# A transformer layer on eight cores: a prelude that keeps the value projection on chip, VectorE alone in the first normalization, and three raw buffers for the weight pieces

**Trace summary.** How to read it: one execution, slowest core, us unless ns; L and a number is a source line. 1 busy time by engine, 2 the same in 40 slices (tenths; PEclk the granted TensorE clock), 3 DMA queues, 4 the chain that set the end, 5 groups by cost and what they waited for, 6 DMA issues and landing times.

```text
span 2250.8 us, 43160 instructions; the slowest of 8 cores (2223.3 to 2250.8 us)
## 1 busy us (share of the span) xinstructions
PE 1787.7 (79%) x15432; PEld 906.5 (40%) x15432; DVE 1200.9 (53%) x1914; ACT 1329.0 (59%) x1398; POOL 386.9 (17%) x452
## 2 busy tenths in 40 slices
PE   2458588567677668898989888898998889878997
PEld 0123133233344334444444444444444444434443
DVE  4352388477655675555433555544255554436673
ACT  2333356667677656677778766777877677631110
POOL 2132356122222321001101110110110011010000
PEclk8688799555555579899986999998699999869999
DMA  9969988456677761032241043233103223402324
GB/s 199 184 71 144 220 261 261 141 173 216 200 222 234 254 188 57 25 119 71 83 118 37 25 126 88 76 103 118 37 25 118 86 71 117 118 1 71 99 85 140
DMA packets 114934, 280.15 MB, mean 124 GB/s; under 512 B 12840, under 2 KB 49960, under 8 KB 106280
## 3 DMA queue, kind: packets, MB, share of 16 engines
q1 hardware_dynamic: 78840, 149.46, 23.7%
q0 software_dynamic: 35888, 127.93, 21.2%
HBM read 271.00 MB, written 25.23 MB: 132 GB/s over the span
## 4 chain that ended last, share of the span: by engine, by line
PE 45%; DMA 18%; DVE 17%; issue 11%; POOL 4%; ACT 3%; DVEq 1%; SPq 1%; POOLq 0%; ACTq 0%
PE pv L805 7%; PE pm L805 7%; PE pvz L791 7%; DMA wfp<-wd 5%; PE pm L819 5%; PE pb L771 4%; DMA qd<-qo 3%; PE pb L805 3%; DMA wmb<-wmod 2%; DMA kd<-qo 2%; DMA wfp<-wu 2%; ACT eB L968 2%; POOL yr L601 2%; DMA wds<-wdq 2%; PE pv L819 1%
## 5 line engine op out<-in xcount | busy, mean ns | idle before, releaser
L966 ACT ACTIVATE eA<-pb,mneg 128x1024 bf16<-128x1024 f32 x512 | 571.6, 1116 | 398.2 <-PE pb L772 389.6
L968 ACT ACTIVATE eB<-pb,mneg 128x1024 bf16<-128x1024 f32 x512 | 567.9, 1109 | 34.2 <-PE pb L778 34.0
L791 PE MATMUL pvz<-vv,eA 128*128 128x65 bf16 x4096 | 252.8, 214 | 103.9 <-DVE nrm L1181 103.4
L791 PEld LDWEIGHTS pvz<-vv,eA 128*128 128x128 bf16 x4096 | 208.4, 110 | 263.8 <-issue 210.7
L771 PE MATMUL pb<-qq,kk 32*128 32x512 bf16 x512 | 238.4, 466 | 44.7 <-ACT eA L966 12.7
L777 PE MATMUL pb<-qq,kk 32*128 32x512 bf16 x512 | 238.8, 466 | 33.6 <-ACT eB L968 33.2
L791 PE MATMUL pvz<-vv,eB 128*128 128x65 bf16 x4096 | 254.5, 214 | 0.0
L778 PE MATMUL pb<-qq,kk 32*128 32x512 bf16 x512 | 242.4, 473 | 0.0
L772 PE MATMUL pb<-qq,kk 32*128 32x512 bf16 x512 | 242.2, 473 | 0.0
L589 POOL TENSOR_TENSOR dif<-nrm 128x256 f32<-128x256 f32 x64 | 54.4, 849 | 950.5 <-DVE nrm L1181 950.5
L791 PEld LDWEIGHTS pvz<-vv,eB 128*128 128x128 bf16 x4096 | 202.3, 112 | 0.0
(11 more groups left out here) (232 smaller groups left out, 2799.1 us busy)
## 6 DMA issues: line engine op xcount, KB each, us to landing
wds<-wdq SPq DMA_DIRECT2D x128, 512.0 KB, 4.1
wfp<-wd POOLq DMA_DIRECT2D x32, 1024.0 KB, 7.7
vv<-vd SPq DMA_DIRECT2D x64, 260.0 KB, 3.8
xt<-wg POOLq DMA_DIRECT2D x16, 1024.0 KB, 9.7
xt<-wu POOLq DMA_DIRECT2D x16, 1024.0 KB, 8.4
kk<-kd SPq DMA_DIRECT2D x128, 128.0 KB, 2.8
wfp<-wg POOLq DMA_DIRECT2D x16, 1024.0 KB, 5.9
wfp<-wu POOLq DMA_DIRECT2D x16, 1024.0 KB, 6.6
```

The costliest lines, as they stand in the source:

```text
L791: ins = t.matmul(pvz[:, o:o + VW], e[:, 512 * h + 128 * c:512 * h + 128 * (c + 1)], va, start=(j == 0 and h == 0 and c == 0), stop=(j == 7 ...
L966: s_.activation(eA[s % 2][:], pb0[:], AF.Exp, scale=float(SCAL), bias=mneg[:, 2 * p:2 * p + 1]).then_inc(sm("exp_a"), 1)
L968: s_.activation(eB[s % 2][:], pb1[:], AF.Exp, scale=float(SCAL), bias=mneg[:, 2 * p + 1:2 * p + 2]).then_inc(sm("exp_b"), 1)
```

**Timings so far.**

| what | value |
|---|---|
| median of 3 runs | 2247.22 us (2245.7 to 2251.97) |
| the profiled execution | 2251.85 us |
| its span, slowest core | 2250.8 us (cores 2223.3 to 2250.8) |
| TensorE busy | 1787.7 us (79%) |
| ScalarE busy | 1329.0 us (59%) |
| VectorE busy | 1200.9 us (53%) |
| GpSimd busy | 386.9 us (17%) |
| chain that ended last | PE 45%, DMA 18%, DVE 17%, issue 11%, POOL 4% |

**Reference program.**

```python
mod = (_silu(L0_c) @ L0_wmod).reshape(L0_c.shape[0], 6, 1, -1)
sa, ca, ga, sb, cb, gb = (mod[:, 0], mod[:, 1], mod[:, 2], mod[:, 3], mod[:, 4], mod[:, 5])
ga = (2 * (ga >= 0) - 1) * jnp.maximum(jnp.abs(ga), 0.25)
gb = (2 * (gb >= 0) - 1) * jnp.maximum(jnp.abs(gb), 0.25)
h = _layernorm(x, axis=-1) * (1 + ca) + sa
x = x + ga * _L0_attn_ref(h, ...)
h = _layernorm(x, axis=-1) * (1 + cb) + sb
x = x + gb * _L0_ffn_ref(h, ...)
# attention: q, k = rope(h @ Wq), rope(h @ Wk); v = h @ Wv
#   w = softmax(q1 k1^T / sqrt(32)) - lam * softmax(q2 k2^T / sqrt(32))
#   out = rmsnorm(w @ v) * subln_g * (1 - LAMBDA_INIT) @ Wo
# feed-forward: every weight is quantized to -1, 0, 1 times mean(|w|), every activation row to 8 bits
gate = jax.nn.silu(_bitlinear(x, w_gate)); up = _bitlinear(x, w_up)
return _bitlinear(gate * up, w_down)
```

**Patch.** The start: the condition vector and the lambda vectors come in two transfers and go first, tokens next, constants behind them, the rotary tables after the last statistics. The value projection is kept in one buffer (`vall`) and stored in four contiguous pieces among the query stores. VectorE normalizes all eight chunks; GpSimd none. The blocks of the modulation matrix get more buffers (two in the space of `wB`), and their products move: four into the value stage, four into the query and key stage. ScalarE interleaves affine steps and value copies. The gate rows are computed between rotary steps, not at step 9 of the attention. The first load of the attention waits only for the stores that it reads. In the first query tile there are three raw buffers in place of two, the 68 pieces are put at other steps, output-projection pieces come after the sums, and the matmuls that turn an attention result (`AT`) come 6 steps behind their pair, not 3.

```diff
+AT_AFTER0 = 6
+NWO, NWC, NRAW = 4, 68, 3
+def _weight_steps():
+    out, s = [], 4
+    while len(out) < NWC:
+        n = len(out)
+        if 32 <= n < 52:
+            slots = (0, 2, 3, 5, 6)
+        elif s >= 130:
+            slots = (2, 6)
+        else:
+            slots = (0, 3, 5) if s % 16 < 8 else (0, 2, 4, 6)
+        if s % 8 in slots:
+            out.append(s)
+        s += 1
+    return out
...
-            return None if d is None else max(d, duo_end(t) + AT_AFTER)
+            return None if d is None else max(d, duo_end(t) + (AT_AFTER0 if t < NDUO - 1 else AT_AFTER))
...
     def wstep(n):
-        return 4 + 2 * n
+        return WSTEP[n]
...
-    MOD_AT = {4: 4, 8: 5, 13: 6, 18: 7, 22: 8, 26: 9}
+    MOD_AT = {10: 4, 15: 5, 26: 6, 31: 7}
+    MOD_QK = {10: 8, 20: 9, 30: 10, 40: 11}
...
+        load_tokens(2)
+        load_tokens(3)
+        y.wait_ge(sm("ln_vec"), 64)
+        y.wait_ge(sm("stat_mm"), 32)
+        y.dma_start(costab[:], ap("costab")).then_inc(sm("tab_in"), 16)
+        y.dma_start(sintab[:], ap("sintab")).then_inc(sm("tab_in"), 16)
+        def store_v(g):
+            y.dma_start(bass.AP(dr["vd"], 4 * g * 128 * NKC * VW, [[NKC * VW, 128], [128 * NKC * VW, 4], [1, NKC * VW]]),
+                        vall[:, 4 * g * NKC * VW:4 * (g + 1) * NKC * VW].rearrange("p (n c) -> p n c", n=4)).then_inc(sm("v_stored"), 16)
...
+            if m in (8, 16, 24, 32):
+                if m == 8:
+                    y.wait_ge(sm("v_copied"), 32)
+                    y.wait_ge(sm("ones_set"), 2)
+                store_v(m // 8 - 1)
-        for i in range(4):
-            y.wait_ge(sm(f"qk_stored{i}"), 256)
-        for i in range(2):
-            y.wait_ge(sm(f"v_stored{i}"), 32)
-        y.wait_ge(sm("qk_mm"), 64)
-        y.wait_ge(sm("modrow_set"), 8)
...
+            if n < 2:
+                y.wait_ge(sm("v_stored"), 64)
+                for i in range(4):
+                    y.wait_ge(sm(f"qk_stored{i}"), 16 * ((15, 14, 14, 14)[i] if n == 0 else 16))
...
         load_mod(2)
         load_mod(3)
         load_square(wA[:], "wv", "wv_in")
+        load_mod(4)
+        load_mod(5)
+        g.wait_ge(sm("mod_mm"), 4)
...
         g.wait_ge(sm("v_mm"), 32)
         load_square(wA[:], "wk", "wk_in")
-        load_mod(10)
-        load_mod(11)
...
+            if m in (2, 12, 22, 32):
+                load_mod(8 + m // 10)
...
         def load_w(n):
-            if n >= 2:
-                g.wait_ge(sm("w_used"), n - 1)
+            if n >= NRAW:
+                g.wait_ge(sm("w_used"), n - NRAW + 1)
...
-            for ci in range(5):
+            for ci in range(NCH):
                 v.tensor_tensor(x[:, tok(ci)], x[:, tok(ci)], mean1[ts % 2][:], ALU.subtract).then_inc(ln, 1)
...
         for m in range(64):
             ts, ps = (m // 8) % 4, bankQ[m % 4]
+            if m >= 44 and m % 2 == 0:
+                gate_row((m - 44) // 10, (m - 44) // 2 % 5)
...
-            if s == 9:
-                gates()
```

More of the change, by code:

```diff
@@ L93, in build_nc @@
     dr["wd"] = nc.dram_tensor("wd", [INNER, D], F32, kind="ExternalInput")
-    dr["cvec"] = nc.dram_tensor("cvec", [D, 1], F32, kind="ExternalInput")
-    for n in ("lq1", "lk1", "lq2", "lk2"):
-        dr[n] = nc.dram_tensor(n, [1, HD], F32, kind="ExternalInput")
+    dr["cvec"] = nc.dram_tensor("cvec", [128, 8], F32, kind="ExternalInput")
+    dr["lqk"] = nc.dram_tensor("lqk", [1, 4 * HD], F32, kind="ExternalInput")
     dr["subg"] = nc.dram_tensor("subg", [128, 1], F32, kind="ExternalInput")
@@ L252, in _emit @@
     lrow = at(base, "lrow", [1, HD], F32)
-    lqs = [at(base, f"lqs{i}", [1, HD], F32) for i in range(4)]
+    lq4 = at(base, "lq4", [1, 4 * HD], F32)
+    lqs = [lq4[:, HD * i:HD * (i + 1)] for i in range(4)]
     subgs = at(base, "subgs", [128, 1], F32)
@@ L283, in _emit @@
     sqb = [at(sp_, f"sqb{i}", [128, QT], BF16) for i in range(2)]
[L284 to L288, removed]
+    sl = ExitStack()
+    mean1 = [at(sl, f"mean1_{i}", [128, QT], F32) for i in range(2)]
+    rs1 = [at(sl, f"rs1_{i}", [128, QT], F32) for i in range(2)]
+    msq1 = at(sl, "msq1", [128, QT], F32)
+    xb = [at(sl, f"xb{i}", [128, QT], BF16) for i in range(4)]
+    xs = [at(sl, f"xs{i}", [128, QT], BF16) for i in range(4)]
+    sl.close()
+    st_ = ExitStack()
+    costab = at(st_, "s_costab", [128, S], F32)
+    sintab = at(st_, "s_sintab", [128, S], F32)
+    st_.close()
     sp_.close()
@@ L306, in _emit @@
     attnq = [at(sa, f"attnq{i}", [128, QT], BF16) for i in range(NCH)]
-    x2 = [at(sa, f"x2_{i}", [128, D], F32) for i in range(NX2)]
+    x2 = [at(sa, f"x2_{i}", [128, D], F32) for i in range(NX2 - 1)]
+    sw_ = ExitStack()
+    wqn = [at(sw_, f"wqn{i}", [128, 2048], FP8) for i in range(2)]
+    sw_.close()
+    x2 = x2 + [at(sa, f"x2_{NX2 - 1}", [128, D], F32)]
     hb = at(sa, "hb", [128, D], F32)
@@ L328, in _emit @@
     wur = at(sa, "wur", [128, 8 * INNER], FP8)
-    wds = [at(sa, f"wds{i}", [128, 4096], FP8) for i in range(NWD)]
[L331 to L335, removed]
+    sw_ = ExitStack()
+    wfp = [at(sw_, f"wfp{i}", [128, 2048], F32) for i in range(NRAW)]
+    wgt = at(sw_, "wgt", [128, 2048], BF16)
+    sw_.close()
+    pT = [at(sa, f"pT{i}", [128, NIC * 128], BF16) for i in range(2)]
+    wds = [at(sa, f"wds{i}", [128, 4096], FP8) for i in range(NWD)]
     pr = [at(sa, f"pr{i}", [128, 512], F32) for i in range(NPR)]
-    pT = [at(sa, f"pT{i}", [128, NIC * 128], BF16) for i in range(2)]
     sa.close()
@@ L398, in wpiece, with wd_turn @@
             return "tern", n
-        if n < 36:
-            return "wo", n - 32
-        return ("sum", n - 4) if n < 52 else ("tern", n - 20)
+        if n < 48:
+            return "sum", n
+        return ("wo", n - 48) if n < 52 else ("tern", n - 20)
     def wstep(n):
-        return 4 + 2 * n
+        return WSTEP[n]
+    def wd_turn(c):
+        i = c % 16
+        return 2 * i if i < 8 else 2 * (i - 8) + 1
     def wchunk_src(c):
@@ L415, in wd_dst, with load_tokens @@
     def wd_dst(c):
-        i = c % 16
+        i = wd_turn(c)
         return bass.AP(dr["wdq"], (4 * (i % 2) + i // 4) * 128 * INNER + 2048 * (i // 2 % 2), [[INNER, 128], [1, 2048]])
-    MOD_AT = {4: 4, 8: 5, 13: 6, 18: 7, 22: 8, 26: 9}
+    MOD_AT = {10: 4, 15: 5, 26: 6, 31: 7}
+    MOD_QK = {10: 8, 20: 9, 30: 10, 40: 11}
+    mod_dst = lambda b: wB[:, 4096 * (b % 2):4096 * (b % 2 + 1)] if b in (2, 3) else wmb[b % 2][:]
     rows = [garow, shrow, cprow, gbrow]
     def sp_program(y):
+        y.dma_start(cvecs[:], ap("cvec")).then_inc(sm("c_in"), 16)
+        y.dma_start(lq4[:], ap("lqk")).then_inc(sm("c_in"), 16)
+        def load_tokens(ts):
+            if ts >= 2:
+                y.wait_ge(sm("h_set"), 8 * (ts - 1))
+            y.dma_start(xt[ts % 2][:].rearrange("p (c t) -> p c t", c=8),
+                        bass.AP(dr["x"], QT * ts, [[S, 128], [128 * S, 8], [1, QT]])).then_inc(sm(f"x_in{ts % 2}"), 16)
+        load_tokens(0)
+        load_tokens(1)
@@ L477, in load_x @@
                 y.wait_ge(sm(f"out_stored{t % NX2}"), 32 * (t // NX2))
-            if t == 1:
-                y.wait_ge(sm("gates_set"), 2)
+            if t == NX2 - 1:
+                for i in range(2):
+                    y.wait_ge(sm(f"wq_stored{i}"), 16 * 8)
             y.dma_start(x2[t % NX2][:], ap("xtok")[128 * t:128 * (t + 1), :]).then_inc(sm(f"x2_in{t % NX2}"), 16)
@@ L483, in load_wd @@
             if q == 0:
+                y.wait_ge(sm("w_used"), NWC)
+            if q < 8:
                 for i in range(2):
-                    y.wait_ge(sm(f"wq_stored{i}"), 16 * 8)
+                    y.wait_ge(sm(f"wq_stored{i}"), 16 * (q + 1))
             if q >= NWD:
@@ L497, in wd_step @@
             if q < NWD:
[L498 removed]
+                return WSTEP[-1] + 3
             p = q - NWD
@@ L525, in pool_program @@
         g.memset(c_avg[:], 1.0 / D).then_inc(sm("ones_set"), 1)
-        for i in range(2):
-            g.memset(v4[i][:].rearrange("p (m c) -> p m c", c=VW)[:, :, VW - 1:VW], 1.0).then_inc(sm("ones_set"), 1)
+        g.memset(vall[:].rearrange("p (m c) -> p m c", c=VW)[:, :, VW - 1:VW], 1.0).then_inc(sm("ones_set"), 1)
         def load_mod(b):
[L530 to L533, removed]
+            if b >= 4:
+                g.wait_ge(sm("mod_mm"), max(b - 1, 4) if b >= 6 else b - 3)
+            g.dma_start(mod_dst(b).rearrange("p (k c) -> p k c", k=8),
+                        bass.AP(dr["wmod"], 512 * b, [[6 * D, 128], [128 * 6 * D, 8], [1, 512]])).then_inc(sm(f"wmod_in{b if b < 4 else 4 + b % 2}"), 16)
         def load_square(dst, wn, sem):
@@ L543, in pool_program @@
         load_square(wA[:], "wv", "wv_in")
+        load_mod(4)
+        load_mod(5)
+        g.wait_ge(sm("mod_mm"), 4)
         load_square(wB[:], "wq", "wq_in")
[L546 to L559, removed]
         def load_sum(c):
-            if c == 0:
-                g.wait_ge(sm("h_set"), 32)
-            if c >= 4:
+            if c < 4:
```

(197 more changed lines are left out.)

72 lines of the change are left out of this document (26 added, 46 removed).

**Predicted.** Transfer waits were taken to bound the prelude, VectorE's order the first query tile. Gains of 24 + 8 + 8 + 49 + 6 = 95 us took 2247 to 2152 us, range 2105 to 2195, chance of faster 0.94.

**Effect.** Run time went down by 4.3%.

The changed kernel took 2150.04 us (median of 4 runs, 2148.5 to 2154.08) against 2246.46 us (2244.28 to 2251.97) for the kernel before on the same chip: a ratio of 0.957, 95% interval 0.9548 to 0.9592, 96 us less. The experiments ran on other chips, where the kernel before took longer, so they are compared by their ratios to it; disturbed runs are left out of all ratios.

What follows compares the result with a forecast made beforehand.

Steps and rivals of the forecast that it cites:

- First tile, 49 us by fewer waits for the normalization and later turns: First query tile, 417 to 781 us: 34 us less wait for the normalization and some 15 from later turns, 49 us.
- The wait for the normalization: First query tile: TensorE's 51.0 us ahead of the value products keeps about 17 us, and 34 go.
- The later turns: First query tile: turns placed later give some 15 us of their estimated 20.
- 6 us more from pieces spread thinly behind the tile: Behind the first query tile: weight pieces now lie more thinly there, a gain of 6 us.
- Value stage, 24 us: Value stage: the 47.95 us modulation wait leaves, but normalization of token blocks three and four ends last; half counted, 24 us.
- Query and key stage 8 us shorter: Query stage: fewer bytes ahead of the first stores, but added blocks, stores and gate operations; 8 us of 34 gained.
- the first values 8 us earlier: Start of the attention: first values loaded early, 8 us gained of an 11.61 us wait.
- The forecast slow end, transfers at their limit: Raw buffers queue against other loads, pieces stretch into the second tile, prelude's gain is lost: about 2275 us; slower, chance 0.03.
- where 40 were forecast: Prelude, to 417 us: value stage 24 us, query stage 8 us and first values 8 us.
- where 55 were: Attention: first query tile 49 us, and 6 us for pieces spread more thinly behind it.

**Why the total was right and several terms were not.**

The main cause of the measured outcome is the third raw weight buffer. With it taken away alone the kernel was about 51 us slower, of 96 gained, and the first query tile took 363.6 us instead of 310.4 (369.2 before). With two buffers a new weight piece is asked for only when one of two has been used, so a piece can't come faster than half of landing, VectorE's work and the issue, an estimate of (7 + 3.7 + 0.8) / 2 = 5.8 us from the traces' rows; 5.96 us were measured, and 5.09 with three buffers, where the steps ask for 5.2. With two, VectorE stands for weights (50.8 us in its ternary work, 12.4 with three), and because it works in order, the normalization behind stands with it, and TensorE with that (57.4 us against 10.9). The Trainium skill, page "Perfetto Trace Analysis", section "Optimization Strategy", reads a gap that repeats on an engine that should be saturated as a possible lack of room for the next tile, by buffer count or tile size. The trace agrees: TensorE's repeated gap ahead of the value products, 57.4 us in all with two buffers, fell to 10.9 with one more.

The prediction said 2152 us from 95 us of gains; 2150.04 us and 96 us were measured. Term by term, by the stages of the traces:

- *First tile, 49 us by fewer waits for the normalization and later turns (the matmuls that turn an attention result, now 6 steps behind their pair): 58.8 (56.0 by the medians of the eight cores).* Right in mechanism, but one source went unnamed. The wait for the normalization fell by 40.1 us (51.0 to 10.9), forecast 34. Its largest single part, 13.66 us, wasn't made by late weights alone: in the kernel before, VectorE computed the gate rows, and one row beside them, in one stretch of 10.5 us (445.2 to 455.7), and three weight pieces and then the normalization came behind it. These lines of the kernel before show the stretch's first and last operation on the gate rows and TensorE's wait:

```profile
445.85 0.67 DVE L1151 TENSOR_SCALAR hb<-garow 128x1024 f32<-128x1024 f32 x1
...
454.50 1.23 DVE L1158 TENSOR_TENSOR gbrow<-hb,x 128x1024 f32<-128x1024 f32 x1
...
472.45 0.60 PE L791 MATMUL pvz<-vv,eA 128*128 128x65 bf16 x8 [13.66 <-DVE nrm L1181]
```

  The change moved the gate rows to the prelude. Steps 16 to 32, where this wait stood, took 55.2 us before (median of the eight cores), 36.9 in the changed kernel, and 39.4 to 39.6 with two buffers, with the old steps, or with the early turns. So some 16 us there stay gained whichever one of these three is undone; that the gate rows' move gained them is argued from the order, as no run put them back. The later turns were forecast at 15 of an estimated 20 us (the trace before has 10.9 in one accumulator bank and 9.3 in the other) and cost 13.1 us of the tile, 12 us of the kernel, when they were put back alone.
- *6 us more from pieces spread thinly behind the tile: 2.9 us lost in the rest of the kernel.* This step failed in sign. With the old steps and three buffers the first tile was 9.6 us longer and the rest 9.0 us shorter: what the spread gains in the first tile is paid behind it, in steps 128 to 160, which took 106.2 to 108.8 us on the cores of that run and 114.5 to 118.3 on those of the changed kernel. The spread's late pieces, at steps 138 to 150, and the loads that wait for the last of them lie there; which of the two costs it wasn't isolated.
- *Value stage, 24 us, as half of a 47.95 us wait for a modulation block, the rest hidden by the normalization of later tokens: 49.1 us.* This is the worst-sized term, and it was wrong in both halves. The 47.95 us in the chain begin at 52.18, 16 us before the first value product; TensorE stood for this block only in their last 12.5 us, and 0.7 in the changed kernel. And such a hole isn't hidden: with two blocks late again TensorE had one of 17.1 us and the stage grew by 17.8 us, because the statistics of the next tokens stand behind that product in TensorE's order, and they and what follows move with it (99.9 us instead of 79.8). The larger part came from something that the prediction didn't name: ScalarE copies a value tile out between two affine steps, not after eight. TensorE's waits for these copies fell from 37.7 to 3.1 us. With that order put back alone TensorE waited 28.9 us for them, the stage was 20.5 us longer and the kernel about 18 us slower. VectorE's normalizing without GpSimd brought little or nothing: with three of eight chunks given back the stage was 3.5 us longer and the kernel the same within the intervals.
- *Query and key stage 8 us shorter and the first values 8 us earlier, 16 us together: this stage is 8.2 us longer.* This step failed in sign. The first values came 3.2 us sooner in the chain of waits. But more lies in the stage now, 51.1 MB against 47.4 by the transfers' totals of the two stretches, at 232 and 224 GB/s: four value stores of 1 MB where there was one, and four modulation blocks where there were two. That these bytes make the stage longer is argued, not shown. The four long waits for query and key stores in the chain (15 to 20 us) each begin just behind a value store on the same queue, at 176.7, 208.8, 237.3 and 267.7 us. The packets fit this order: the value store's 512 packets of 2080 bytes move inside the wait each time (all but 9 of them in the fourth), while modulation blocks move in none of the second wait and in a part of the others. The bulk loads on GpSimd's queue move beside them, and no run tells what each costs.
- *The start wasn't counted: 6.6 us*, with the first tokens at 16.3 us where they came at 28.6; the modulation blocks (43.65 us in the chain) and then the value weights, which TensorE awaits for 11.7 us there, keep the rest of it.

So the prelude gave 47.5 us where 40 were forecast, and the attention 55.9 where 55 were: terms that were too small and two of the wrong sign cancel, so that the total came as close as it did is partly luck. The forecast slow end, transfers at their limit, didn't come: behind the first 40 us of the first tile three buffers moved 222 to 296 GB/s in 40 us stretches, where the kernel before moved 197 to 277.

The gate rows' move out of the first tile, the single value buffer, the new order of the weight pieces and the order of the first loads were not tried alone. Undone singly, the third buffer, the steps and the turns add to 53.2 + 9.6 + 13.1 = 75.9 us of the tile (63.3 by the medians of the eight cores), more than the 58.8 (56.0) that it gained, before the gate rows are counted; so these parts aren't independent.

**What to carry to other kernels.**

A ring of buffers sets a rate: landing, use and issue of one, divided by the number of buffers (here 5.8 us estimated and 5.96 measured with two). Where the consumer is an engine that works in order, put that time beside the steps' spacing, because each late piece is charged to whatever stands behind it; so is work that nobody waits for, such as gate rows computed in one stretch ahead of a normalization. In a stage of producers and copies, let the engine that frees the banks alternate between freeing and feeding. Read what a wait costs from the engine that stands, not from the length of a span in the chain (12.5 of 47.95 us here). A wait ahead of the statistics counted whole, 17.8 us of stage for 17.1 us of hole; don't halve one because another chain looks next.

**What was not expected of the hardware.**

GpSimd at work beside it made VectorE's subtraction of two fp32 inputs slow: median 1.744 us a chunk in the kernel before, 0.682 us alone. These rows give a line's instructions with shortest, median and longest time in ns, of the kernel before, then of the changed one:

```profile
L1038 DVE TENSOR_TENSOR xt<-xt,mean x20: 628/1744/1750, 47.1 to 166.9; 128x512 f32<-128x512 f32 x20
```

```profile
L1076 DVE TENSOR_TENSOR xt<-xt,mean x32: 679/682/685, 35.7 to 117.0; 128x512 f32<-128x512 f32 x32
```

In the kernel before, three of the five chunks of each block fall beside GpSimd's scaling and take 1.74 to 1.75 us, the other two 0.63 to 0.68. So the subtraction of eight chunks cost VectorE alone 4.9 us and that of five beside GpSimd 6.2; with the scaling that follows, the five took 9.2 us and the eight 9.8, and GpSimd's help freed almost no time. With three of eight chunks given back to GpSimd in the changed kernel the slow ones came back, fewer in this line because GpSimd then also worked beside VectorE's scaling; the longest lasted through three instructions of GpSimd:

```profile
L1097 DVE TENSOR_TENSOR xt<-xt,mean x20: 678/825/4781, 36.2 to 119.4; 128x512 f32<-128x512 f32 x20
```

The Trainium skill, page "SBUF — State Buffer", section "SBUF: two separate sides", states that the port pair these two engines share is an exclusive lock that is held for a whole instruction, also against a VectorE operation with two SBUF inputs where GpSimd's reads SBUF. The trace agrees, with 1.744 against 0.682 us.

TensorE's granted clock stayed at its lower level (0.50, 1.2 GHz) in the whole of the first tile, though with three buffers the engine was busy 36.64 of 40 us. This window of the changed kernel gives busy time of TensorE, its weight loads, VectorE, ScalarE and GpSimd, the granted clock, and the transfers' share and rate:

```profile
460.00:500.00 40.00, 36.64 (x358) 20.43 (x355) 33.04 (x29) 36.18 (x36) 15.99 (x14) 0.50 0.73 222
```

ScalarE is busy 36.18 us of it, so by an estimate from this row a faster TensorE could win at most the other 3.8 us there: the tile now runs close to the exponentials' pace. The clock rose to its upper level at 705 us, just behind the first matmuls of the output projection (703.3 us); in the kernel before it rose behind the same matmuls (816.1 us), at 818.
